# Gate and up stage of a quantised feed-forward layer: three of six inner tiles multiplied on GpSimd, two blocks of x scaled there too

**Trace summary.** How to read it: one execution, slowest core, us unless ns; L and a number is a source line. 1 busy time by engine, 2 the same in 40 slices (tenths; PEclk the granted TensorE clock), 3 DMA queues, 4 the chain that set the end, 5 groups by cost and what they waited for, 6 DMA issues and landing times.

```text
span 456.3 us, 6587 instructions
## 1 busy us (share of the span) xinstructions
PE 406.9 (89%) x2186; PEld 309.0 (68%) x2188; DVE 259.3 (57%) x504; ACT 208.1 (46%) x390; POOL 219.2 (48%) x356
## 2 busy tenths in 40 slices
PE   7999999999886799999999999899969995687494
PEld 7667778877775388888888885577636884232242
DVE  1577898999923254511101003497595885389785
ACT  3465686767652142221122204554223355786452
POOL 5359577888865410211011111576765663364053
PEclk9999999999998599999999999899988998599559
DMA  8229991000000227655463304200000000000023
GB/s 245 93 83 304 394 379 46 13 24 25 26 23 31 71 82 275 225 166 187 158 230 122 121 24 122 85 1 1 0 0 1 0 0 1 2 1 0 1 69 115
DMA packets 20974, 42.74 MB, mean 94 GB/s; under 512 B 2399, under 2 KB 15762, under 8 KB 18768
## 3 DMA queue, kind: packets, MB, share of 16 engines
q1 hardware_dynamic: 19056, 37.06, 24.3%
q0 software_dynamic: 1888, 5.30, 3.3%
HBM read 31.56 MB, written 11.14 MB: 94 GB/s over the span
## 4 chain that ended last, share of the span: by engine, by line
PE 63%; DVE 11%; issue 10%; POOL 9%; ACT 4%; DMA 1%; ACTq 0%; SPq 0%; POOLq 0%; DVEq 0%
PE ps L730 48%; PE ps L800 5%; PE ps L826 4%; POOL wbuf L665 3%; PE ps L763 2%; POOL rstd L529 2%; POOL wbuf L685 1%; DMA w0b<-in_w 1%; DVE wbuf L1847 1%; DVE hmaxs L1803 1%; DVE wbuf L1708 1%; PE ps L962 1%; DVE wbuf L1845 1%; DVE pool L1496 1%; PE ps L776 1%
## 5 line engine op out<-in xcount | busy, mean ns | idle before, releaser
L1330 ACT ACTIVATE pool<-ps,b 128x256 f32<-128x256 f32 x64 | 26.8, 471 | 70.5 <-PE ps L730 70.4
L730 PE MATMUL ps<-dspT,wbuf 128*128 128x256 f32 x256 | 57.0, 381 | 0.0
L730 PE MATMUL ps<-wbuf,pool 128*128 128x256 f32 x256 | 56.4, 379 | 0.0
L640 POOL DMA_INDIRECT expert_rows_by_token<-pool,eids x16 | 15.7, 982 | 82.1 <-DVE pool L1651 79.7
L1651 DVE TENSOR_TENSOR pool<-ps,b 128x512 f32<-128x512 f32 x8 | 5.5, 691 | 84.3 <-PE ps L730 84.3
L730 PEld LDWEIGHTS ps<-wbuf,pool 128*128 128x128 f32 x256 | 48.6, 190 | 6.6
L730 PEld LDWEIGHTS ps<-dspT,wbuf 128*128 128x128 f32 x256 | 48.4, 191 | 6.7 <-issue 0.3
L553 POOL TENSOR_TENSOR pool<-pool,rden 128x1232 f32<-128x1232 f32 x16 | 36.1, 2257 | 10.7 <-DVE rden L1512 10.7
L1230 ACT ACTIVATE xn<-x,nmr,rstd 128x256 f32<-128x256 f32 (+1 forms) x48 | 26.2, 594 | 24.5 <-POOL nmr L531 23.0
L1212 ACT COPY pool<-ps 104x512 f32<-104x512 f32 x48 | 26.5, 586 | 18.8 <-PE ps L826 18.8
L730 PE MATMUL ps<-w1b,w0b 128*128 128x512 bf16 (+1 forms) x94 | 24.6, 412 | 5.8 <-DVE w1b L1781 3.4
(11 more groups left out here) (228 smaller groups left out, 867.1 us busy)
## 6 DMA issues: line engine op xcount, KB each, us to landing
wbuf<-in_w SPq DMA_DIRECT2D x16, 1024.0 KB, 5.0
dispatched<-pool SPq DMA_DIRECT2D x4, 514.0 KB, 7.5
dsp<-dispatched SPq DMA_DIRECT2D x8, 257.0 KB, 5.6
expert_rows_by_token<-pool SPq DMA_DIRECT2D x4, 512.0 KB, 12.9
pool<-expert_rows_by_token SPq DMA_DIRECT2D x8, 256.0 KB, 5.3
out<-x SPq DMA_DIRECT2D x8, 256.0 KB, 2.2
x<-in_x SPq DMA_DIRECT2D x1, 1280.0 KB, 7.9
w0b<-in_w SPq DMA_DIRECT2D x4, 256.0 KB, 7.1
```

What stands on the lines that cost most here:

```text
L640: gp.indirect_dma_start(out=ytok, out_offset=bass.IndirectOffsetOnAxis(ap=eids[:, bass.ds(r.n * 2 + t, 1)], axis=0), in_=yex[:, r.parity, ...
L730: return pe.matmul(o, l, r, start=(k == 0), stop=(k == n - 1))
L1330: act.activation(hid[:, r.parity, f], ps[:, 2 + f // 2, (f % 2) * CAP:(f % 2 + 1) * CAP], ACT.Gelu_apprx_tanh, bias=b1[:, bass.ds(r.n * FK ...
```

**Old kernel.**

| | us |
|---|---|
| device time, median of 3 runs | 458.32 (457.52 to 458.48) |
| profiled execution: its own time | 458.09 |
| profiled execution: its span in the trace | 456.3 |

**Reference program.**

```python
def _act_fake_quant(x, clip_factor):
    scale = jax.nn.sigmoid(clip_factor) * jnp.max(jnp.abs(x)) / QMAX
    return jnp.clip(_ste_round(x / scale), -QMAX - 1.0, QMAX) * scale
...
xq = _act_fake_quant(x, clip_x[0])
gate = jnp.einsum('bsh,ih->bsi', xq, _weight_fake_quant(w_gate))
up = jnp.einsum('bsh,ih->bsi', xq, _weight_fake_quant(w_up))
h = _act_fake_quant(jax.nn.silu(gate) * up, clip_down[0])
return jnp.einsum('bsi,hi->bsh', h, _weight_fake_quant(w_down))
```

**Patch.** GC becomes the tiles 0, 2 and 4, with three buffers (GB) in place of two between ScalarE and GpSimd. The scaling of x for the third and fourth block moves from ScalarE to GpSimd, where each of the three passes over x follows one of the three products of an earlier block. On VectorE the maximum over tiles 0 to 2 of a block moves behind the multiply of tile 5; in the last block the groups are tiles 0 to 3, taken ahead of the multiply of tile 5, and tiles 4 and 5.

```diff
-GC = (1, 4)
+GC = (0, 2, 4)
+GB = 3
...
-NMAX = 1 + 2 * (B * TQ // NB) + 1 + 1
+NMAX = 1 + 2 * (B * TQ // NB) + 1
...
-            def clip_x(n):
+            def clip_x(n, step):
 
                 f = ygT[:, :, n * NB:(n + 1) * NB]
-                gp.wait_ge(xr, n + 1)
-                gp.tensor_scalar(f, f, MAGIC + QMAX, MAGIC - QMAX - 1.0, ALU.min, ALU.max).then_inc(xg, 1)
-                gp.wait_ge(xg, 2 * n - 1)
-                gp.tensor_scalar(xqT[:, :, n * NB:(n + 1) * NB], f, -MAGIC, 1.0, ALU.add, ALU.mult).then_inc(xg, 1)
+                done = 2 if n == 1 else 3 * n - 1
+                if step == 0:
+                    gp.tensor_scalar(f, f, sx[:, 1:2], MAGIC, ALU.mult, ALU.add).then_inc(xg, 1)
+                elif step == 1:
+                    if n == 1:
+                        gp.wait_ge(xr, 2)
+                    else:
+                        gp.wait_ge(xg, done - 2)
+                    gp.tensor_scalar(f, f, MAGIC + QMAX, MAGIC - QMAX - 1.0, ALU.min, ALU.max).then_inc(xg, 1)
+                else:
+                    gp.wait_ge(xg, done - 1)
+                    gp.tensor_scalar(xqT[:, :, n * NB:(n + 1) * NB], f, -MAGIC, 1.0, ALU.add, ALU.mult).then_inc(xg, 1)
...
-            clip_x(1)
+            clip_x(1, 1)
+            clip_x(1, 2)
             for b in range(NQ):
-                gated(b, 0)
-                if b + 2 < NQ:
-                    clip_x(b + 2)
-                gated(b, 1)
+                for j in range(len(GC)):
+                    gated(b, j)
+                    if b + 2 < NQ:
+                        clip_x(b + 2, j)
...
-                        if g >= 2:
-                            act.wait_ge(hp.sem, g - 1)
+                        if g >= GB:
+                            act.wait_ge(hp.sem, g - GB + 1)
...
-                    if m == 1 and r.n + 2 < NQ:
-                        round_x(r.n + 2)
...
                 product(r, VC[1])
                 if b:
                     hidden_max(p, 3, IK)
+                if b == NQ - 1:
+                    hidden_max(r, 0, 4)
                 product(r, VC[2])
-                hidden_max(r, 0, 3)
-                product(r, VC[3])
-            hidden_max(r, 3, IK - 1)
-            hidden_max(r, IK - 1, IK)
+                if b < NQ - 1:
+                    hidden_max(r, 0, 3)
+            hidden_max(r, 4, IK)
```

More of the change, by code:

```diff
@@ L156, in build @@
         (u1, u2) = carve(wbuf, [(2, 2, D), (2, 2, D)])
-        hqw, silp, upp, sil = carve(wbuf, [(2 * IK * TQ // 2,), (2, NB), (2, NB), (SB, NB)])
+        hqw, silp, upp, sil = carve(wbuf, [(2 * IK * TQ // 2,), (GB, NB), (GB, NB), (SB, NB)])
         hq = hqw.bitcast(BF16).rearrange("p (u m s) -> p u m s", u=2, m=IK)
@@ L711, in gated @@
                 gp.wait_ge(si.sem, si.at(r, m + 1))
-                u = (b * len(GC) + j) % 2
+                u = (b * len(GC) + j) % GB
                 gp.tensor_tensor(hT[:, m, b * NB:(b + 1) * NB], silp[:, u], upp[:, u], ALU.mult).then_inc(hp.sem, 1)
-            clip_x(1)
+            clip_x(1, 1)
+            clip_x(1, 2)
             for b in range(NQ):
-                gated(b, 0)
-                if b + 2 < NQ:
-                    clip_x(b + 2)
-                gated(b, 1)
+                for j in range(len(GC)):
+                    gated(b, j)
+                    if b + 2 < NQ:
+                        clip_x(b + 2, j)
             def last(r):
@@ L1152, in gate_up @@
                 if r.n:
-                    pe.wait_ge(xg, 2 * r.n)
+                    pe.wait_ge(xg, 2 if r.n == 1 else 3 * r.n - 1)
                 else:
@@ L1422, in silu @@
                         g = r.n * len(GC) + j
-                        if g >= 2:
-                            act.wait_ge(hp.sem, g - 1)
-                        act.activation(silp[0:n, g % 2], ps[0:n, bank, :], ACT.Silu, scale=sgu[0:n, 0, m:m + 1]).then_inc(si.sem, 1)
-                        act.activation(upp[0:n, g % 2], ps[0:n, bank + 1, :], ACT.Identity, scale=sgu[0:n, 1, m:m + 1]).then_inc(ue.sem, 1)
+                        if g >= GB:
+                            act.wait_ge(hp.sem, g - GB + 1)
+                        act.activation(silp[0:n, g % GB], ps[0:n, bank, :], ACT.Silu, scale=sgu[0:n, 0, m:m + 1]).then_inc(si.sem, 1)
+                        act.activation(upp[0:n, g % GB], ps[0:n, bank + 1, :], ACT.Identity, scale=sgu[0:n, 1, m:m + 1]).then_inc(ue.sem, 1)
                     else:
```

**Estimate beforehand.** VectorE was taken to set the stage's pace: from 401.6 us, 20.6 us of work and perhaps 0.3 us of waits put the final maximum near 422.5 us, 1.6 us earlier; 458.3 - 1.6 = 456.7 us, range 455.5 to 458.5.

**Outcome.** About level: a run takes 0.46% less time than it did.

| | before | after |
|---|---|---|
| device time, median of 14 runs, us | 458.56 (456.42 to 464.07) | 456.75 (453.94 to 457.49) |
| ratio, 95% interval | | 0.9954 (0.994 to 0.9969) |
| profiled execution: its span, us | 456.3 | 454.3 |

The ratio is worth 2.1 us of 458.56 us, with 1.4 to 2.8 us inside its interval; the two medians lie 1.81 us apart. The change made the kernel faster by about half a per cent.

What follows compares the result with a forecast made beforehand.

Steps and rivals of the forecast that it cites:

- The forecast time: Whole kernel: final maximum near 422.5 us, 1.6 us earlier, what follows untouched, so 458.3 - 1.6 = 456.7 us.
- the loads on the other engines: GpSimd 6.9 us for each of the first two blocks, ScalarE about 5.3 us for nine operations, under VectorE's 5.7 us.
- TensorE's second block: TensorE at full clock needs about 5.2 us for a block of 512 tokens.
- GpSimd's scaling, feared as the way to a slower kernel: Scaling of x takes some 4 us, not 1.04 us; TensorE starves, time near 461 us; slower by over 0.2%: 0.15.
- where the gain comes from: VectorE sets the stage's pace; one multiply fewer in each block takes 4 x 0.742 = 2.97 us from it.
- what ate the rest of the multiplies' 2.97 us: First maximum on VectorE stands behind the product of the block's last tile, starting near 401.6 us; not all 2.97 us arrives.
- two sizes in VectorE's sum: From the first maximum: six maxima of 1.742 us, about 3.5 us, nine multiplies: 20.6 us, plus perhaps 0.3 us of waits.

**Why the kernel got faster, and where the prediction missed.**

**The main cause, stated outright.** The stage works through four blocks of 512 tokens and ends with the final maximum of |h|, for which the down product waits. Two things made the stage shorter from its second block on, and they add up. Moving the rounding of x from ScalarE to GpSimd is the larger: done alone it shortened the way from the second block's start to the final maximum by 1.12 us (24.23 to 23.11 us), since ScalarE's rounding had stood between two silus while VectorE waited 1.99 us for the second of them. Moving four of VectorE's multiplies to GpSimd, with the maxima regrouped, is the smaller: without the move of the rounding it gained 0.71 us (24.23 to 23.52 us). Both together gave 1.82 us (22.41 us). In the profiled execution 0.28 us of that went back, because TensorE's clock rose 8.07 us behind the first rounding of x instead of 7.59 us, and the second block started 10.45 us instead of 10.17 us behind it, so that from the stage's start to the final maximum it was 1.54 us. The times of the two halves (ratios 0.9995 and 0.9973, each uncertain by about 0.3%) are too coarse to tell them apart, or from no gain at all; the split rests on the traces, one execution of each.

**The forecast time.** The prediction gave 456.7 us from a final maximum at 422.5 us, 1.6 us earlier; measured were 456.75 us and 422.56 us. By the ratio the gain is 2.1 us, and its interval, 1.4 to 2.8 us, holds the forecast 1.6 us. The sum came out right, but not all its steps, and that it did so to 0.1 us is luck, as two of its sizes missed by over 1 us in opposite directions.

**Held: the loads on the other engines.** The prediction gave GpSimd 6.9 us for each of the first two blocks, x of the third block near 403 us and of the fourth near 410 us, and ScalarE about 5.3 us a block. In the trace x was ready at 402.22 + 1.05 = 403.27 us and 409.29 + 1.04 = 410.33 us, and TensorE went into the fourth block at 411.26 us without waiting for it. ScalarE's nine operations of the second block took 401.23 to 406.63 us, 5.40 us (nine starts 0.57 us apart, from which the prediction worked, make 5.13 us), and GpSimd's part in that block 403.22 to 410.30 us, 7.08 us. TensorE's second block took 405.56 - 400.15 = 5.41 us, where the prediction had 5.2 us. GpSimd's scaling, feared as the way to a slower kernel at 4 us, took 1.120 us. The Trainium skill, in "GPSIMD Engine Reference", section "Performance versus the Vector engine", puts an operation with two inputs at about 2.6 cycles an element, and simple ones as low as 1.03. By that a product over 512 elements would be dearer per element than a pass over x of 1,024, an estimate from that page; the trace agrees, with 1.270 us for the product, 2.5 ns an element, against 1.04 to 1.12 us for a pass, 1.0 to 1.1 ns an element.

**Missed: where the gain comes from.** The prediction said that VectorE sets the pace of the stage, so that the multiplies taken from it, 2.97 us, less a late start of its run, are the gain. It named VectorE's wait behind ScalarE's rounding of x in the second block, but moved the rounding only to give ScalarE room, and took ScalarE to be under VectorE's pace. In that block ScalarE worked without a recorded wait and its silus came last: the move of the rounding brought 1.12 us of the 1.82 us and the multiplies only about 0.7 us.

**Missed: what ate the rest of the multiplies' 2.97 us.** The prediction said that the first maximum, now behind the multiply of the first block's last tile, starts near 401.6 us, which makes VectorE's run begin some 1.8 us late. It does start late, at 401.8 us instead of 399.8 us, but that costs nothing. With that one maximum put back ahead of the multiply the way from the second block on was 22.40 us against 22.41 us, and VectorE simply waited longer (0.98 us instead of 0.64 us, and 0.39 us at a place where it had not waited), as the silu it needs came no earlier behind the block's start. What sets VectorE's pace up to there is TensorE in the first block, at the lower clock for most of it, and then ScalarE: nine operations a block, in the second block 0.57 to 0.59 us from start to start. The multiplies pay as follows. One of the four lies in the first block, where VectorE waits anyhow. Behind VectorE's second multiply of the second block the kernel before had 10 more multiplies to do and the new one has 7, three fewer of 0.66 us from start to start, 2.0 us. Against that, moving the products puts more ScalarE work ahead of that multiply: 4.69 us behind the block's start, against 404.22 - 400.40 = 3.82 us with the rounding alone moved, 0.87 us later. Some 0.4 us more goes in short waits behind it, the largest 0.32 us, for a silu of the last block. That leaves the 0.7 us.

**Missed, and cancelled: two sizes in VectorE's sum.** The prediction priced the run from the first maximum to the final one at 20.6 us of work and 0.3 us of waits, by the mean recorded lengths (1.742 and 0.742 us). In the trace operations of VectorE that wait for nothing start 1.66 and 0.66 us behind one another, 0.08 us less than their records are long. So the work was 6 x 1.66 + 9 x 0.66 + 3.44 for the last block's maxima = 19.3 us, and the waits were the other 1.4 us of the 422.56 - 401.81 = 20.75 us. A sum that is 1.3 us too high in one term and 1.1 us too low in the other looks right only at its foot: that was luck.

**The rest of the time.** The profiled executions differ by 2.0 us, the stage by 1.54 us. The remaining 0.43 us lies behind the final maximum (456.3 - 424.13 = 32.17 us before, 454.3 - 422.56 = 31.74 us after), in code that the change doesn't touch. With the rounding moved alone this part took 456.0 - 423.51 = 32.49 us and with the maximum put back 455.7 - 423.19 = 32.51 us, so a difference of this size is no more than executions differ by; its cause was not followed. The measured ratio's interval, 1.4 to 2.8 us, holds the stage's 1.54 us by itself.

**What to carry to other kernels.**

When an engine is called the pace of a stage, look at what ended each of its waits before counting its work: here taking one operation of another engine out from ahead of a wait of 1.99 us was worth 1.12 us, more than the 0.71 us for four operations of the busiest engine. Work taken from the pacing engine pays only where that engine isn't waiting, and what it costs the engine that takes it over, or that feeds it, comes off. Sum runs of one engine by the distance from start to start of its operations, and name the waits apart.

**What the runs showed of the hardware.**

TensorE stood idle for about 3 us ahead of the stage. Its clock was at the lower level (1.2 GHz, 0.50 in the granted clock) when the stage's matmuls began, and it rose to full (2.4 GHz, 1.00) within the first block. Here are the busy times by stretch of the kernel after, then of the same kernel with the maximum over the first block's tiles 0 to 2 ahead of the multiply of its last tile (behind the length the busy times of TensorE's matmuls, its weight loads, VectorE, ScalarE and GpSimd; the first figure behind them is the granted clock):

```profile
391.80:397.80 6.00, 5.98 (x15) 2.07 (x16) 0.75 (x1) 2.60 (x5) 4.37 (x4) 0.50 0.00 1
397.80:400.15 2.35, 2.35 (x11) 0.83 (x9) 0.75 (x1) 2.17 (x5) 1.56 (x2) 1.00 0.00 0
```

```profile
393.70:397.30 3.60, 3.60 (x9) 1.29 (x10) 0.00 (x0) 1.28 (x3) 2.25 (x3) 0.51 0.00 0
397.30:400.80 3.50, 3.50 (x17) 1.34 (x15) 1.48 (x2) 3.28 (x6) 3.32 (x3) 1.00 0.01 2
```

The same matmuls, without a pause between them, had run for 6.0 us in one execution and for 3.7 us in the other when the clock rose. The second block then started 10.45 us and 9.26 us behind the first rounding of x. These 1.19 us are more than either half of the change brought, and look like a gain of the kernel where they are none. The Trainium skill, in "TensorE: Matmul & The Clock Gate", "Part 1: The HAM clock gate", says that the moment of the rise isn't tied to the kernel's start and differs from run to run; these traces agree, with 6.0 and 3.7 us. The 500 ns either way that it gives for the difference are too few here: the two executions lie 2.25 us apart. Two executions are best compared from a mark behind the rise.
